# Moving the graph attention of a pass into the pass before it, from the values to the projected sums, in a four-layer tower kernel

## The chip, the cores and the metric

The kernel runs on one core of one Trainium2 chip. The metric is the device time of one execution in microseconds (us), the median of several runs. TensorE is called PE below, its weight loads PEld, VectorE is DVE, ScalarE is ACT, GpSimd is POOL and SyncE is SP.

## The reference, cut to what matters

Eight sequences of 256 tokens go through a token stage and then four layers, each an attention and a feed-forward part; every part gets the layer-normed rows and its result is added to h. The first attention is the one that the change touches. It attends over a fixed graph.

```python
def _L0_attn_ref(x, edge_index, Wq, bq, Wk, bk, Wv, bv, Wo, bo, gamma, beta):
    q = (x @ Wq + bq).reshape(b, n, H, DH)     # H = 8 heads of DH = 8; k and v likewise
...
    mask = jnp.zeros((n, n), bool).at[diag, diag].set(True)
    mask = mask.at[edge_index[0], edge_index[1]].set(True)
    scores = jnp.where(mask[None, None], scores, -jnp.inf)
    w = jax.nn.softmax(scores, axis=-1)
    attended = jnp.einsum('bhnm,bmhd->bnhd', w, v).reshape(b, n, D)
    out = attended @ Wo + bo
    return _layer_norm(out + x, gamma, beta)

h = _L0_tok_ref(x, ...)                       # h depends on the token alone (64 tokens)
h = h + _L0_attn_ref(_layernorm(h), ...)
h = h + _L0_ffn_ref(_layernorm(h), ...)       # top 6 of 64 lattices, "L0_ffn"
h = h + _L1_attn_ref(...); h = h + _L1_ffn_ref(...)
h = h + _L2_attn_ref(...); h = h + _L2_ffn_ref(...)
h = h + _L3_attn_ref(...)                     # one head of 64, not masked
h = h + _L3_ffn_ref(...)                      # rms norm, 4-head attention, router, 8 experts of 170
```

All of it is in fp32 apart from masks and one-hot rows. Since h before the first attention depends on the token alone, the kernel keeps tables with one row per token: `tabs[:, 0]` is h, `tabs[:, 1]` is its layer norm, `score_tab` and `vblk` give scores and values. The attention of a sequence is then made from one-hot rows of its tokens (`hotT`, `hot`) and from counts of allowed edges (`allow`). Nothing in it waits for the layers of the sequence before.

## The kernel before, in words

Each engine has one program, written out by hand in order, and the engines wait for each other by counting semaphores. After a setup (edges into `allow`, token tables, about 60 us) a loop of four passes (`PASSES`) takes two sequences at a time, the chains c = 0 and 1 (`CH`), each of two tiles t of 128 tokens. A pass takes about 269 us. Almost every step is done for chain 0 and then for chain 1, so that one engine works on one chain while the next engine works on the other. PSUM has eight banks, `bank(c, 0)` to `bank(c, 3)` for each chain.

`mm` (line 447) is a product on PE and `turn` (line 451) a transpose through PE. `hold(j, n)` issues n products of the identity with itself into `bank(0, j)`; nobody reads them, and they stand where PE would wait. `features(name, src, rest, busy)` is `hold(rest, busy)` and then a transpose of both chains' rows as soon as `rows_ready` says so; `project` multiplies them with a weight. `nth(n, c)` is 2n+c+1, and `due(s, n, ahead)` adds what the passes before, and `ahead` more, have added to the semaphore s.

A part of the graph attention of pass i+1 is already done in pass i: the tokens and the edge counts in the first layer's second half (`tokens`, `graph_counts`, `graph_penalties`), scores, maximum, shift and exponential around the third layer (`graph_scores`, `graph_max`, `graph_shift`, `graph_exp`). What is left stands at the start of its own pass, in this order:

1. PE: `graph_rows(0)` (four bf16 products for the edges, two products with `tabs` for h and its norm), the last transposes of the pass before (`sequences_out`), `graph_rows(1)`, `hold(6, 3)`.
2. DVE: the last additions of the pass before (line 2068, `closed`), the exponentials times the edges (line 1760, `sm`), copies of h and of its norm (lines 1766 and 1767).
3. PE transposes `sm`, ACT copies it (line 1224, `pT`), PE makes the values, ACT copies them (line 1227), PE turns them back (`a0_av`), DVE divides (lines 1773 and 1777, into `att`).
4. PE turns the result, ACT copies it (line 1152), PE projects it with `L0_Wo`, and `post_norm` adds the norm of h (line 1567), makes the statistics (lines 1521 to 1528), POOL raises the variance to the power -0.5 (line 409), DVE scales (lines 1571 to 1578).
5. `norm_rows("L0_ffn_pre")` and the transposes of its rows `xd` after `hold(0, 25)`.

In the late part of a pass three places matter. In the second layer's feed-forward part (`L2`'s experts) PE has `hold(3, 4)`, and DVE waits for the experts' products before line 1964. In the last layer, after its attention, `features("L3_qkv_in", xc, busy=25)` waits for two norms on DVE and POOL; DVE ropes the projection from line 2005 on. After the 4-head attention PE multiplies with `wo3`, and `features("L3_moe_in", ..., busy=11)` waits for the rows `xd` of an rms norm; `project(..., busy=2)` makes the router's logits, copied in line 1587, and `route`, an exponential and a load of ACT's table for Silu (line 1343) come ahead of the experts' hidden units (line 2054), their transposes and products, and the last copy on ACT (line 1349).

## Time and profile before

| | us |
|---|---|
| runs | 1159.99, 1152.86, 1157.85 |
| median of the runs | 1157.85 |
| the profiled execution, its own time | 1151.06 |
| its span, first to last instruction | 1149.3 |
| PE busy in it | 1059.2 (92%) |
| DVE busy | 770.1 (67%) |
| ACT busy | 519.6 (45%) |
| POOL busy | 152.0 (13%) |
| chain that ended last: PE, DVE, ACT, POOL | 63%, 23%, 6%, 5% |

The profiled execution is 6.8 us under the median of the runs. Busy shares count the `hold` products too, so PE's 92% does not say how much of its work is needed. The granted clock of TensorE over the span is 0.99 of its full 2.4 GHz. A product in fp32 stands in the trace as two records, a transpose or a product in bf16 as one.

### The profile page before, as it was taken

How to read it: one execution, taken by the hardware profiler on the slowest of the kernel's cores; microseconds unless marked ns; L12 is line 12 of the kernel's file. 1: busy time of each engine (PE TensorE's matmuls, PEld its weight loads, DVE VectorE, ACT ScalarE, POOL GpSimd, SP SyncE). 2: the span in 40 equal slices, each digit the busy share in tenths (PEclk: the TensorE clock that was granted, in tenths of full speed). 3: DMA queues.
4: the chain of work that ended last, by engine and by line, in shares of the span. 5: the costliest groups of instructions: out<-in, count | busy, mean ns of one | idle time of the engine just before them, and what ended most of it. 6: DMA issues, size and time to landing. Idle time of an engine off the chain costs nothing.

```text
span 1149.3 us, 20746 instructions
## 1 busy us (share of the span) xinstructions
PE 1059.2 (92%) x7951; PEld 757.5 (66%) x7951; DVE 770.1 (67%) x2902; ACT 519.6 (45%) x1394; POOL 152.0 (13%) x152
## 2 busy tenths in 40 slices
PE   5899899899899999899989989999989989989987
PEld 4767565677658666666657766666756866567764
DVE  7867688555577678665565778665565778844556
ACT  6714289222444259431452439631253428922244
POOL 1000340000001170000001044000100125000010
PEclk9999999999999999999999999999999999999999
DMA  8005000000001300000000500000000400000000
GB/s 228 2 1 116 1 1 2 1 1 1 1 6 40 76 1 2 1 1 1 1 1 6 116 1 1 1 1 1 1 1 6 106 11 1 1 1 1 1 1 5
DMA packets 6718, 21.46 MB, mean 19 GB/s; under 512 B 3474, under 2 KB 4307, under 8 KB 4828
## 3 DMA queue, kind: packets, MB, share of 16 engines
q1 hardware_dynamic: 6620, 20.15, 7.6%
q8 instruction: 62, 1.02, 0.4%
q14 instruction: 36, 0.29, 0.1%
HBM read 19.10 MB, written 1.05 MB: 18 GB/s over the span
## 4 chain that ended last, share of the span: by engine, by line
PE 63%; DVE 23%; ACT 6%; POOL 5%; issue 2%; DMA 1%; SPq 0%; POOLq 0%; DVEq 0%
PE ps L447 47%; PE ps L451 16%; POOL rstd L409 5%; DVE att L2054 2%; DVE parts L1521 2%; ACT pr L1198 2%; DVE qT L2054 1%; ACT pT L1133 1%; DVE xc L1968 1%; DVE mv L1525 1%; DVE xn L1560 1%; DVE att L1839 1%; DMA vecs<-in_vecs 1%; ACT prT L1188 1%; DVE mx L1700 1%
## 5 line engine op out<-in xcount | busy, mean ns | idle before, releaser
L447 PE MATMUL ps<-pack_early 128*128 128x128 f32 x1766 | 229.3, 280 | 0.2
L447 PEld LDWEIGHTS ps<-pack_early 128*128 128x128 f32 x1766 | 211.0, 193 | 11.9 <-issue 10.2
L409 POOL TENSOR_TENSOR rstd<-st,half 128x2 f32<-128x2 f32 x96 | 68.6, 728 | 903.2 <-DVE st L1528 780.8
L1172 ACT ACTIVATE pr<-ps,nb,exs 128x128 f32<-128x128 f32 (+1 forms) x256 | 126.9, 513 | 1.0 <-DVE nb L1628 1.0
L451 PE MATMUL ps<-pack_early,pr 128*128 128x128 f32 x536 | 79.2, 282 | 15.2 <-DVE pr L1638 7.4
L451 PEld LDWEIGHTS ps<-pack_early,pr 128*128 128x128 f32 x536 | 57.2, 141 | 42.5 <-DVE pr L1638 14.3
L1152 ACT ACTIVATE xT<-ps 64x256 f32<-64x256 f32 (+1 forms) x56 | 21.2, 379 | 136.3 <-PE ps L451 136.3
L1621 DVE TENSOR_REDUCE mx<-ps 128x2 f32<-128x256 f32 (+1 forms) x128 | 65.3, 552 | 15.6 <-PE ps L447 14.5
L447 PE MATMUL ps<-pack_late,xT 128*128 128x64 f32 (+4 forms) x288 | 67.3, 368 | 3.9 <-DVE sm L1847 3.7
L1638 DVE TENSOR_SCALAR pr<-pr,rr 128x128 f32<-128x128 f32 (+1 forms) x256 | 64.6, 317 | 2.3
L1243 ACT ACTIVATE zT<-ps 128x512 f32<-128x512 f32 x80 | 44.3, 595 | 39.4 <-PE ps L451 39.4
L1163 ACT ACTIVATE prT<-ps 128x768 f32<-128x768 f32 x64 | 51.9, 812 | 19.7 <-PE ps L451 14.3
L447 PE MATMUL ps<-kT,qT 64*128 64x128 f32 (+1 forms) x512 | 60.3, 355 | 0.0
L447 PEld LDWEIGHTS ps<-pack_late,xT 128*128 128x128 f32 (+1 forms) x288 | 42.4, 203 | 24.8 <-issue 14.3
L1816 DVE TENSOR_TENSOR zb<-xd,sel 128x512 f32<-128x512 f32 x80 | 50.5, 687 | 9.2 <-PE ps L451 9.0
L447 PE MATMUL ps<-prT,vv 128*64 128x256 f32 (+1 forms) x512 | 55.5, 338 | 0.0
L416 POOL TENSOR_TENSOR exs<-qsum,half 128x4 f32<-128x4 f32 (+1 forms) x32 | 51.7, 1644 | 16.2 <-DVE qsum L1854 13.4
L1172 ACT ACTIVATION_READ_ACCUMULATOR pr<-ps,nb,exs 128x1 f32 x256 | 53.3, 208 | 0.0
L447 PE MATMUL ps<-pT,pack_late 128*64 128x256 f32 (+1 forms) x256 | 49.5, 388 | 0.2 <-DVE pT L1892 0.2
L1198 ACT ACTIVATE pr<-ps,nb 128x128 f32<-128x128 f32 (+1 forms) x96 | 39.9, 432 | 18.5 <-DVE nb L1674 11.0
L447 PEld LDWEIGHTS ps<-kT,qT 64*128 64x128 f32 x512 | 34.2, 190 | 20.9 <-issue 20.9
L447 PE MATMUL ps<-w,xT 64*128 64x340 f32 x256 | 42.0, 466 | 6.2 <-DVE att L2054 6.2
(335 smaller groups left out, 1974.3 us busy)
## 6 DMA issues: line engine op xcount, KB each, us to landing
att<-prob_by_expert SPq DMA_DIRECT2D x16, 512.0 KB, 7.9
qT<-prob_by_expert SPq DMA_DIRECT2D x8, 512.0 KB, 13.6
pack_late<-in_late SPq DMA_DIRECT2D x1, 2752.0 KB
pack_early<-in_early SPq DMA_DIRECT2D x1, 704.5 KB, 5.6
w<-in_late SPq DMA_DIRECT2D x2, 340.0 KB
pack_early<-in_early SPq DMA_DIRECT2D x1, 544.0 KB
att<-in_ids SPq DMA_DIRECT2D x1, 512.0 KB
prob_by_expert<-prT SPq DMA_DIRECT2D x4, 128.0 KB, 2.2
```

Source lines behind the costliest of these rows:

```text
L409: nc.gpsimd.tensor_tensor(rstd[c][:, 0:2], st[c][:, 2, 0:2], half[:, 0:1].to_broadcast([P, 2]), ALU.pow).then_inc(rstd_ready, 1)
L416: nc.gpsimd.tensor_tensor(exs[c][:, t, lo:hi], qsum[c][:, t, lo:hi], half[:, 0:1].to_broadcast([P, hi - lo]), ALU.pow).then_inc(scales_rea ...
L447: return nc.tensor.matmul(o, l, r, start=start, stop=stop, **k)
L451: return nc.tensor.transpose(o, i, ident[0:k, 0:k])
L1163: a(prT[c][:], ps[:, 4 * c + 2:4 * c + 4, :].rearrange("p a b -> p (a b)")[:, 0:6 * P], ACT.Copy).then_inc(at_probsT, 1)
L1172: last = a(pr[c][:, 3 * P * e + at:3 * P * e + at + wd], bank(c, e)[:, at:at + wd], ACT.Exp, bias=nb[c][:, 2 * t + e:2 * t + e + 1], scale ...
L1198: last = a(pr[c][:, x:x + wd], bank(c, e)[:, at:at + wd], ACT.Exp, bias=nb[c][:, 2 * t + e:2 * t + e + 1], scale=scale(s, c, e, t), accum_ ...
L1243: a(zT[x % 2][c][:], bank(c, x % 2), ACT.Copy).then_inc(zT_ready, 1)
L1621: last[c] = done(v.tensor_reduce(mx[c][:, 2 * t:2 * t + 2], ps[:, 4 * c:4 * c + 2, at:at + wd], AX.X, ALU.max))
L1638: q = v.tensor_scalar(x, x, rr[c][:, 2 * t + e:2 * t + e + 1], None, ALU.mult)
L1816: v.tensor_tensor(zb[x % 2][c][:].rearrange("p (b a) d -> p b a d", a=2), xd[c][:, t, 0:1, :].unsqueeze(1).to_broadcast([P, 4, 2, D]), by_ ...
L2054: q = v.scalar_tensor_tensor(hid[t][c][:, x * HIDDEN3:(x + 1) * HIDDEN3], bank(c, b)[:, HIDDEN3:2 * HIDDEN3], prob[c][:, t, x:x + 1], th[c ...
```

## The change

In passes 0 to 2 the rest of the graph attention of the next pass is made too, up to the sum that the norm needs: the edges' products in place of `hold(3, 4)` in the second layer's experts, the multiplication by the edges (`graph_weights`) on DVE after the experts' gate, the values (`graph_values`) on PE and ACT in place of `hold(1, 25)` before `features("L3_qkv_in")`, the division (`graph_divided`) on DVE ahead of the roping, and projection and sum (`graph_sums`, `graph_sum`) between the product with `wo3` and the router's rows, in place of `hold(0, 11)`. The norm of h is no longer added by DVE but accumulated in PSUM with the projection: four products with `tabs` for h, four for its norm and four with `L0_Wo`. The next pass begins with the statistics. Pass 0 does all of it in its own beginning, in the new form. The last additions of a pass now use `x3` in place of `h`, since `h` is no longer held.

```diff
+            def graph_edges(c):
                 for t in TILES:
                     for j in TILES:
-                        mm(bank(c, 3)[:, T + t * D:T + (t + 1) * D], allow[:, j, t * P:(t + 1) * P], hot[c][:, j, :],
-                           start=(j == 0), stop=(j == 1))
-                for t in TILES:
-                    last = mm(bank(c, 3)[:, t * P:(t + 1) * P], hotT[c][0:D, t * P:(t + 1) * P],
-                              tabs[:].rearrange("p a b -> p (a b)"))
-                last.then_inc(a0_rows, 1)
+                        last = mm(bank(c, 3)[:, T + t * D:T + (t + 1) * D], allow[:, j, t * P:(t + 1) * P], hot[c][:, j, :],
+                                  start=(j == 0), stop=(j == 1))
+                last.then_inc(a0_edges, 1)
+            def graph_values(ahead):
...
+            def graph_sums(ahead):
+                for c in CH:
+                    pe.wait_ge(a0_out, due(a0_out, c + 1, ahead))
+                    for t in TILES:
+                        last = turn(bank(c, 1)[0:D, t * P:(t + 1) * P], ao[c][:, t, :])
+                    last.then_inc(a0_outT_ps, 1)
+                for c in CH:
+                    for t in TILES:
+                        mm(bank(c, 0)[:, P + t * D:P + (t + 1) * D], hotT[c][0:D, t * P:(t + 1) * P], tabs[:, 0, :])
+                for c in CH:
+                    pe.wait_ge(a0_outT, due(a0_outT, c + 1, ahead))
+                    for t in TILES:
+                        mm(bank(c, 0)[:, t * D:(t + 1) * D], hotT[c][0:D, t * P:(t + 1) * P], tabs[:, 1, :],
+                           start=True, stop=False)
+                        last = mm(bank(c, 0)[:, t * D:(t + 1) * D], xT[c][0:D + 1, t * P:(t + 1) * P], w("L0_Wo"),
+                                  start=False, stop=True)
+                    last.then_inc(a0_sum_ps, 1)
...
-                hold(2 if i == 0 else 6, 16 if i == 0 else 3)
-                if i == 0:
+                    hold(2, 16)
                     pe.wait_ge(folded, 1)
+                    graph_values(0)
+                    hold(0, 3)
+                    graph_sums(0)
+                else:
+                    sequences_out()
                 n = TURN["L0_ffn_in"]
-                hold(0, 25)
+                hold(1, 25)
...
-                hold(3, 4)
+                if i + 1 < PASSES:
+                    for c in CH:
+                        graph_edges(c)
+                else:
+                    hold(3, 4)
...
+                if i + 1 < PASSES:
+                    pe.wait_ge(a0_probs, due(a0_probs, 2, 1))
...
-                features("L3_qkv_in", xc, busy=25)
+                if i + 1 < PASSES:
+                    graph_values(1)
+                features("L3_qkv_in", xc, rest=0, busy=25 if i + 1 == PASSES else 3)
                 project(TURN["L3_qkv_in"], xT, wide("L3_wqkv"))
                 hold(0, 4)
+                if i + 1 < PASSES:
+                    pe.wait_ge(a0_out, due(a0_out, 2, 1))
...
-                features("L3_moe_in", [xd[c][:].rearrange("p t a d -> p t (a d)") for c in CH], P, busy=11)
-                project(TURN["L3_moe_in"], xT2, w("L3_router"), busy=2)
+                if i + 1 < PASSES:
+                    graph_sums(1)
+                features("L3_moe_in", [xd[c][:].rearrange("p t a d -> p t (a d)") for c in CH], P, rest=1, busy=11 if i + 1 == PASSES else 2)
+                project(TURN["L3_moe_in"], xT2, w("L3_router"), busy=2 if i + 1 == PASSES else 0)
                 for y in range(8):
                     for c in CH:
+                        if y == 0 and i + 1 < PASSES:
+                            pe.wait_ge(a0_sum, due(a0_sum, c + 1, 1))
```

On DVE, in its order; `graph_weights`, `graph_divided` and `graph_normed` hold the lines 1760, 1773 to 1777 and 1571 to 1578 of before, with `ao` for `att` and without the addition of line 1573, which `graph_sum` makes:

```diff
+                def graph_sum(ahead):
+                    for c in CH:
+                        dve.wait_ge(a0_sum_ps, due(a0_sum_ps, c + 1, ahead))
+                        done(v.tensor_tensor(sq[c][:], tv(bank(c, 0)[:, P:2 * P]), bcast_heads(vecs[:, 1, :], 2), ALU.add))
+                        v.tensor_copy(xn[c][:], tv(bank(c, 0)[:, 0:P])).then_inc(a0_sum, 1)
+                if i == 0:
+                    graph_weights(0)
+                    graph_divided(0)
+                    graph_sum(0)
+                graph_stats(0)
+                graph_normed(0)
...
+                if i + 1 < PASSES:
+                    graph_weights(1)
                 for c in CH:
                     for t in TILES:
                         dve.wait_ge(f2_y, due(f2_y, 2 * c + t + 1))
...
                     v.tensor_tensor(xc[c][:], x3[c][:], bcast(rstd[c][:, 0:2], D), ALU.mult).then_inc(rows_ready, 1)
+                if i + 1 < PASSES:
+                    graph_divided(1)
...
                     q.then_inc(rows_ready, 1)
+                if i + 1 < PASSES:
+                    graph_sum(1)
-                route(8, 8, 2)
+                route(7, 8, 2)
```

On ACT, `graph_copies(1)` (lines 1224 and 1227 of before) stands ahead of `features("L3_qkv_in")`, and `graph_turned(1)` (the copy of the turned result) ahead of `features("L3_moe_in", P)`. POOL's power for this norm (`graph_rsqrt`) stays at the start of the pass, under a semaphore of its own.

## Rows read from the trace of the kernel before

**Rows 1.** Windows: length, PE, PEld, DVE, ACT, POOL busy, PEclk, DMA share, GB/s.

```profile
611.00:616.00 5.00, 4.87 (x49) 3.85 (x50) 3.54 (x8) 1.75 (x2) 0.00 (x0) 1.00 0.12 26
616.00:621.00 5.00, 4.79 (x48) 3.88 (x48) 1.70 (x9) 1.71 (x5) 0.00 (x0) 1.00 0.00 0
...
586.00:590.00 4.00, 3.10 (x19) 1.76 (x17) 2.93 (x32) 2.30 (x6) 0.00 (x0) 1.00 0.02 4
```

**Rows 2.** Chain of work that ended last, around the third pass's start: start us, us.

```profile
599.11 3.01 PE ps L451 x24
...
611.83 1.14 DVE sm L1760
...
621.01 0.52 DVE parts L1521 x4
```

**Rows 3.** Timeline, same boundary: start, us, operation, count, idle before and releaser.

```profile
610.12 0.38 ACT L1349 ACTIVATE xT<-ps 128x256 f32<-128x256 f32 x1 [2.16 <-PE ps L447]
...
610.87 0.44 PE L451 MATMUL ps<-pack_early,xT 128*128 128x128 f32 x2
...
611.35 0.49 DVE L2068 TENSOR_TENSOR pack_early<-h,ps 128x128 f32<-128x128 f32 x2 [3.12 <-PE ps L451]
...
620.47 5.66 PEld L447 LDWEIGHTS ps<-pack_early 128*128 128x128 f32 x50
...
626.59 0.20 PEld L451 LDWEIGHTS ps<-pack_early,xd 128*128 128x128 f32 x2 [0.46 <-DVE xd L1560]
```

**Rows 4.** Timeline, POOL alone, around the same boundary.

```profile
621.96 1.79 POOL L409 TENSOR_TENSOR rstd<-st,half 128x2 f32<-128x2 f32 x2 [38.31 <-DVE st L1528]
625.21 1.37 POOL L409 TENSOR_TENSOR rstd<-st,half 128x2 f32<-128x2 f32 x2 [1.46 <-DVE st L1528]
```

**Rows 5.** Timeline, experts of the second layer, second pass.

```profile
526.70 0.69 DVE L1964 TENSOR_TENSOR zb<-ps,sel 128x512 f32<-128x512 f32 x1 [7.26 <-PE ps L447]
```

**Rows 6.** Timeline, wait for the last layer's first rows, second pass.

```profile
553.42 5.66 PEld L447 LDWEIGHTS ps<-pack_early 128*128 128x128 f32 x50
...
559.47 0.14 PEld L451 LDWEIGHTS ps<-pack_early,xc 128*64 128x64 f32 x2 [0.38 <-DVE xc L1998]
...
559.79 0.29 DVE L1998 TENSOR_TENSOR xc<-x,rstd 128x128 f32<-128x128 f32 x1 [0.37 <-POOL rstd L409]
...
561.10 0.22 DVE L2005 COPY v<-ps 128x64 f32<-128x64 f32 x1 [1.01 <-PE ps L447]
```

**Rows 7.** Timeline, values and division where they stand now, third pass.

```profile
613.01 0.86 PEld L451 LDWEIGHTS ps<-pack_early,sm 128*128 128x128 f32 x8 [0.28 <-DVE sm L1760]
...
617.80 0.75 PEld L447 LDWEIGHTS ps<-pack_early 128*128 128x128 f32 x6
617.89 0.26 DVE L1773 RECIPROCAL rr<-ps 128x16 f32<-128x16 f32 x1 [3.01 <-PE ps L451]
...
618.74 0.36 DVE L1777 TENSOR_TENSOR att<-ps,rr 128x64 f32<-128x64 f32 x2
...
619.47 1.07 PEld L447 LDWEIGHTS ps<-pack_early,xT 65*128 65x128 f32 x8 [0.18 <-ACT xT L1152]
```

**Rows 8.** Timeline, wait for the router's rows, second pass.

```profile
580.79 2.54 PEld L447 LDWEIGHTS ps<-pack_early 128*128 128x128 f32 x22
...
584.22 0.20 PEld L451 LDWEIGHTS ps<-pack_early,xd 128*128 128x128 f32 x2 [0.46 <-DVE xd L2024]
...
584.69 0.38 ACT L1152 ACTIVATE xT<-ps 128x256 f32<-128x256 f32 x1 [0.28 <-PE ps L451]
...
586.12 0.18 DVE L1587 COPY lg<-ps 128x16 f32<-128x16 f32 x1 [0.27 <-PE ps L447]
```

**Rows 9.** Timeline, start of pass 0.

```profile
68.43 0.52 PEld L447 LDWEIGHTS ps<-tabs,hotT 64*128 64x128 f32 x4
...
70.39 2.33 DVE L1760 TENSOR_TENSOR sm<-sm,ps 128x1024 f32<-128x1024 f32 x2
...
73.11 1.78 PEld L451 LDWEIGHTS ps<-pack_early,sm 128*128 128x128 f32 x16
```

More of the change, by code:

```diff
@@ L283, in build @@
         proj_ready = sem("projection_ready")
-        a0_counts, a0_rows, a0_pen, a0_scores, a0_max, a0_exp, a0_probs, a0_probsT_ps, a0_probsT, a0_avT_ps, a0_avT, a0_av = [
-            sem("a0_" + n) for n in ("counts", "rows", "pen", "scores", "max", "exp", "probs", "probsT_ps", "probsT", "avT_ps", "avT", "av")]
+        a0_counts, a0_edges, a0_pen, a0_scores, a0_max, a0_exp, a0_probs, a0_probsT_ps, a0_probsT, a0_avT_ps, a0_avT, a0_av = [
+            sem("a0_" + n) for n in ("counts", "edges", "pen", "scores", "max", "exp", "probs", "probsT_ps", "probsT", "avT_ps", "avT", "av")]
+        a0_out, a0_outT_ps, a0_outT, a0_sum_ps, a0_sum, a0_var, a0_rstd = [
+            sem("a0_" + n) for n in ("out", "outT_ps", "outT", "sum_ps", "sum", "var", "rstd")]
         shifted = sem("logits_shifted")
@@ L805, in _ @@
                 for c in CH:
-                    pe.wait_ge(a0_avT, due(a0_avT, c + 1))
+                    pe.wait_ge(a0_avT, due(a0_avT, c + 1, ahead))
                     for t in TILES:
-                        last = turn(bank(c, 2)[:, T + t * P:T + (t + 1) * P], xT2[c][:, t * P:(t + 1) * P])
+                        last = turn(bank(c, 1)[:, T + t * P:T + (t + 1) * P], xT2[c][:, t * P:(t + 1) * P])
                     last.then_inc(a0_av, 1)
-                features("L0_attn_out", [att[c][:, :, 0:D] for c in CH], busy=3)
@@ L1774, in _, with graph_centred, graph_scaled @@
+                def graph_centred(c):
+                    for t in TILES:
+                        last[c] = done(v.scalar_tensor_tensor(xc[c][:, t, :], xn[c][:, t, :], mv[c][:, t, 0:1], vecs[:, 0, :],
+                                                              ALU.subtract, ALU.mult))
+                def graph_scaled(ahead, c):
+                    dve.wait_ge(a0_rstd, due(a0_rstd, c + 1, ahead))
                     after(last[c])
                     for t in TILES:
-                        x = slice(4 * t, 4 * t + 4)
```

155 lines of the change are left out of this document (93 added, 62 removed), and 2 rows, old and new, of the table A_PASS.

## The prediction, made before the changed kernel was seen

> **What bounds the kernel now.** The shares of busy time come first: PE is at 92%, but part of that is `hold`, which nobody reads, so the share alone settles nothing. The chain that ended last is the view to trust. It goes through every engine in turn, 63% PE and 23% DVE, and at the start of a pass it shows a long ladder of short steps. In the third pass it stands at the multiplication by the edges at 611.83 and reaches the statistics of the first norm at 621.01 [rows 2]: 9.18 us in which the only work is the rest of the graph attention. The starts of the second and fourth pass have the same 9.18 us. In the windows over this stretch PE seems full, 4.87 and 4.79 of 5.00 us, while DVE has 3.54 and 1.70 and ACT 1.75 and 1.71 [rows 1]; much of PE's part is again `hold`. The stretch is bound by hand-overs between engines, and nothing beside it needs its time.
>
> **What goes away at a boundary.** At the end of a pass ACT's last copy is ready at 610.12 + 0.38 = 610.50, but PE turns it only at 610.87, behind the first `graph_rows` [rows 3]. With `sequences_out` alone in that place it starts at about 610.54, so 0.33 us earlier. The two last additions on DVE come that much earlier, and the statistics follow right behind them instead of the edges' multiplication: 0.33 + 9.18 = 9.51 us. What is late next is the chain of norms itself, which is unchanged. Two things in it could get in the way. PE's `hold(1, 25)` lasts 5.66 us and in before ends at 626.13, 0.46 us ahead of the rows it waits for at 626.59 [rows 3]; moved with its predecessor it would start at about 610.8 and end at 616.4, with the rows due at 617.1, so it stays out of the way. And POOL: its two powers take 1.79 us in this norm and 1.37 us in the next [rows 4], where DVE stands still; after the change DVE has four operations beside them instead of six, since the addition of line 1573 has moved. I take 0.2 us of gain, between 0 (nothing changes) and 0.42 (1.79 - 1.37), nearer the middle because DVE's scaling of chain 0 still overlaps the second power. Nothing on SP's queue is moved: the store of the result and the table's stores and loads keep their order and only start earlier with the chain. POOL's queue keeps its order as well.
>
> The GPSIMD Engine Reference of the Trainium skill (Key points) says why: POOL shares its SBUF interfaces with VectorE and contends with instructions that have two SBUF inputs. By that rule alone the two removed additions give back the whole difference, and the sum would be 0.2 us a pass better than mine.
>
> **The edges and the multiplication by them.** `hold(3, 4)`, eight records or about 0.9 us by the 50 in 5.66 us [rows 3], becomes eight bf16 records, which I put at no more than those. They wait for nothing, and PE waits behind them for DVE anyway: no cost. The multiplication goes to DVE, where before line 1964 it sits idle for 7.26 us [rows 5]; it costs two times 1.14 [rows 2], 2.3 us, and starts as the idle time starts. If that cover were gone it would cost 2.3 us a pass. The wait for `a0_probs` on PE, with the last layer's first holds behind it, is met some 10 us before PE comes there.
>
> **The values.** Where they stand now, PE needs from 613.01 to 617.80 + 0.75 = 618.55 for transposes, values, the turning back and a `hold` of 3, waits for ACT included: 5.54 us [rows 7]. Their new place is that of 25 holds, 553.42 to 559.08, ahead of rows that PE gets at 559.47 [rows 6]. Put in there, they end at 553.42 + 5.54 = 558.96: 0.5 us to spare. ACT idles there, and DVE and POOL are busy with the norms that set the end. Cost 0, at most 0.5 us if PE or ACT takes 1 us longer than now; there is no gain to be had, since the rows come when they come.
>
> **The division.** It is put on DVE after line 1998, and the roping at line 2005 with all of the 4-head attention is queued behind it. It lasts from 617.89 to 618.74 + 0.36 = 619.10, 1.21 us [rows 7]. DVE can begin it at about 560.0, as the last operation at 559.79 is let go, and the roping starts at 561.10 after an idle time of 1.01 us [rows 6]. 560.0 + 1.2 = 561.2: 0.1 us on the path, with bounds 0 and 0.25. PE's new wait for `a0_out` comes behind `hold(0, 4)`, when the division is over.
>
> **The sums.** This is the one place where the moved work doesn't fit. PE has 580.79 to 584.22 there, the holds being 2.54 us of it [rows 8]. `graph_sums` is four transposes (four times 0.107, as 0.86 us for eight [rows 7]), then four products for h, four for its norm and four with `L0_Wo`. A product of this width is two records, and eight such records take 1.07 us [rows 7]. The sum is 0.43 + 3 x 1.07 = 3.64 us; I take 3.5, for the eight products with `tabs` have a narrower weight (0.52 for four records [rows 9], 1.04 for eight). From 580.8 that is 584.3, and the `hold` of 2 adds 0.43: 584.75. The transposes of both chains then follow each other, 0.21 each, chain 1's at 584.96 instead of 584.22. But PE's two holds inside `project` are gone, so that from there ACT's second copy sets the pace: before it started at 584.69, 0.47 after the transposes, and would now at about 585.5, ending at 585.9. Chain 0's two products run from 585.65 to 586.1, chain 1's to 586.6 with 0.1 to 0.15 of latency, and line 1587, at 586.12 in before [rows 8], comes at about 586.7. Delay 0.6 us. Bounds: 0.3, if the weights load in 0.107 as the holds do, and 2.0, if nearly all of 3.5 + 0.43 - 2.54 = 1.4 us stays and ACT or DVE adds the rest of a hand-over. All that follows, router, exponential, ACT's table, experts, is queued behind it and moves with it. DVE's `graph_sum`, four operations of about 0.2, falls into DVE's wait for the router's logits, 1 us at least, and its semaphore is there before PE asks at y = 0.
>
> **Pass 0** keeps everything in its own path. PE is behind its holds there: without two times 0.64 us of `tabs` products in the old `graph_rows` (0.52 and the gap [rows 9]) the 16 holds end at 71.8 instead of 73.11, and the first chain's edges' multiplication, begun at 70.39, is over at 71.6 [rows 9], so 1.3 us is gained. In return PE has the products for h and the norm between transposes and projection, eight of 0.27, less the 0.2 us that it waited for ACT: 1.95 us more. DVE's extra operation adds 0.2. Together 0.85, and I take +0.8, between -0.4 (DVE's removed additions in the norm count in full) and +1.9 (the 1.3 us don't come).
>
> **The sum.** A boundary: 9.51 + 0.2 - 0.1 - 0.6 = 9.0 us, three times 27.0. Less 0.8 in pass 0: 26.2 us. The profiled execution would go from 1151.06 to 1124.9 (span 1123.1), and the median of runs, 6.8 us above it, from 1157.85 to 1131.6. Ends: 3 x (9.51 + 0.42 - 0.3) + 0.4 = 29.3 gives 1128.6; 3 x (9.51 - 0.25 - 0.5 - 2.0) - 1.9 = 18.4 gives 1139.5.
>
> **Rivals.**
> *The moved work stays exposed in its new places* (12%). If PE doesn't get ahead at both waits, some 1.5 us at the values and 2 us at the sums come onto the path a pass, and the division follows late. 3 x (9.7 - 3.5) - 0.8 = 17.8 us, 1140. For it: the spare time at the values is only 0.5 us and none is left at the sums. Against it: every duration used is that of the same instruction in the same trace.
> *It doesn't do what it says* (3%). If one of the added waits is met only late (the PE wait for `a0_sum`, or DVE's for `a0_av` ahead of the roping), the ladder of 9.2 us is not hidden but stands elsewhere: 9.51 - 9.2 leaves 0.3 us a pass, less 0.8: no change, 1158. The order of steps above speaks against it.
> *TensorE's clock falls to its lower level* (2%), the case on the slow side. The holds that keep the array busy go, and products that wait for ACT take their place. Where would that decide? Where would that decide? From the experts' transposes at 599.11 [rows 2] to the last ones, 610.87 + 0.44 [rows 3], 12.2 us of the chain are PE's; at 1.2 instead of 2.4 GHz they alone take 12.2 us more, above the 9.0 that a boundary gives, so the change loses as soon as the lower clock covers over 9 us of PE's chain a pass. The price, with these alone, is 3 x (12.2 - 9.0) + 0.8 = 10.4 us, 1168. Against it: the same values with the same gaps ran at a granted clock of 1.00 at the boundary, as did 586 to 590, where PE was busy for 3.10 of 4.00 us [rows 1]. The page TensorE: Matmul & The Clock Gate of the Trainium skill (HAM oscillation — how this bites in real kernels) warns of idle gaps in PE; the holes left here, about 1 us each, did not lower the clock in this trace.
>
> **How the numbers follow.** My forecast and its neighbours within the ends have 83%, the rivals 12, 3 and 2. The likeliest gives 1131.6. The range is 1126 to 1139.5: the ends of the costs, and below them 2.5 us for the scatter of a median, since the three runs lie 7 us apart; the first rival is partly in it. About 1%, 12 us, is what a measurement of this kernel can tell from none: faster by over 1% needs 12 us of gain, which the forecast and the first rival give, 0.94; same 0.03, the second rival; slower 0.03, for the clock and what I don't see.
>
> **What the profile after would show.** The statistics straight behind line 2068's additions at three boundaries and a pass of about 260 us, not 269. In the late part of passes 0 to 2: DVE's idle time before the experts' products cut to some 5 us; PE reaching the last layer's first rows before they are ready; the roping 0.1 us later against line 1998; no hold left to speak of ahead of the router's rows and the logits' copy 0.6 us later against the rms norm; POOL's two powers at about 1.6 us. A granted clock of 1.00 throughout. I would be wrong if PE is seen waiting at one of the four new waits, if the sums' products take more than 0.134 a record, or if the clock in the windows from 553 on falls.

## The result, and the profile after

| | before | after |
|---|---|---|
| runs, us | 1159.99, 1152.86, 1157.85, 1158.32 | 1146.24, 1137.05, 1145.46, 1142.13 |
| median | 1158.09 | 1143.8 |
| ratio of the runs | | 0.9896, 95% interval 0.9857 to 0.9935 |
| profiled execution | 1151.06 | 1146.24 |
| its span, granted clock | 1149.3, 0.990 | 1144.2, 0.964 |

The change gains 14.3 us in the medians, about 1%. Forecast were 26.2. The time, 1143.8, lies above the upper end of the range, 1139.5: **the prediction was wrong**. The two profiled executions stand only 5.1 us apart, because that of before lies 6.8 us under the median of the runs shown ahead of the prediction and that of after 2.4 us above its own median. So stages are compared below, not totals.

TensorE's clock in the page of the profile after, in 40 equal slices of the span. In before each of the 40 digits is a 9:

```profile
PEclk9989999999989979999989999999989998999999
```

Six slices of 28.6 us are at 0.7 or 0.8 now. The next table cuts a pass by the first start of certain operations, named by their lines in after, and gives the time between two of them, in passes 0 to 2 (of the first row, at the three boundaries).

| stage, us | before | after | forecast for one |
|---|---|---|---|
| last additions of a pass (L2171) to ACT's copy of the next pass's transposed rows (L1284) | 16.68, 16.68, 16.68 | 7.17, 7.18, 7.12 | -9.38 |
| first hidden unit (L2157) to the last additions | 21.45, 21.46, 21.46 | 21.29, 21.14, 21.12 | -0.33 |
| experts of `L2` with the edges' products (L2043 to L2091) | 40.67, 40.67, 40.67 | 40.67, 42.35, 42.32 | 0 |
| from there to the additions behind `wo3` (L2119): values, division | 24.25, 24.25, 24.25 | 24.25, 24.25, 24.25 | +0.1 |
| from there to the first hidden unit (L2157): sums | 9.40, 9.39, 9.39 | 13.06, 13.48, 13.31 | +0.6 |
| pass 0, from 60 us to L1284 | 27.78 | 30.12 | +0.8 |

By this table the three boundaries give 28.6 us and 0.8 more before the additions, the sums take back 11.7, the experts 3.3 and pass 0 2.3: 12.0 us of gain. What lies between these stages, the attention of `L1` above all, is 7.0 us longer in after's profiled execution (12.0 - 7.0 = 5.0, the difference of the spans to 0.1); it is taken up under "What stays open".

**The boundary** in the timeline after (start, us, engine, operation, count, idle before and releaser). It answers to [rows 3] and [rows 4]:

```profile
615.18 0.38 ACT L1403 ACTIVATE xT<-ps 128x256 f32<-128x256 f32 x1 [2.16 <-PE ps L457]
615.62 0.20 PEld L461 LDWEIGHTS ps<-pack_early,xT 128*128 128x128 f32 x2 [0.94 <-ACT xT L1403]
...
615.78 5.66 PEld L457 LDWEIGHTS ps<-pack_early 128*128 128x128 f32 x50
...
616.09 0.49 DVE L2171 TENSOR_TENSOR pack_early<-x,ps 128x128 f32<-128x128 f32 x2 [2.81 <-PE ps L461]
616.50 0.60 DVE L1844 BATCH_NORM_STATS2 parts<-xn 128x6 f32<-128x64 f32 x4
...
617.52 1.46 POOL L430 TENSOR_TENSOR rstd<-st,half 128x2 f32<-128x2 f32 x2 [32.91 <-DVE st L1852]
...
621.83 0.20 PEld L461 LDWEIGHTS ps<-pack_early,xd 128*128 128x128 f32 x2 [0.39 <-DVE xd L1614]
```

PE turns ACT's copy 0.06 us after it is ready (615.56 to 615.62), where it was 0.37 in before. The statistics follow the additions after 0.41 us, where it was 9.66 in before [rows 2, 3]. PE's 25 holds end at 621.44, 0.39 us ahead of the rows, and POOL's powers take 1.46 instead of 1.79.

**The values** in the timeline after, to be held against [rows 6]:

```profile
554.45 1.92 PE L461 MATMUL ps<-pack_early,sm 128*128 128x128 f32 x16
...
559.05 0.75 PEld L457 LDWEIGHTS ps<-pack_early 128*128 128x128 f32 x6
...
560.44 0.14 PEld L461 LDWEIGHTS ps<-pack_early,xc 128*64 128x64 f32 x2 [0.64 <-DVE xc L2097]
...
560.97 0.25 DVE L1824 RECIPROCAL rr<-ps 128x16 f32<-128x16 f32 x1
...
562.08 0.21 DVE L2106 COPY v<-ps 128x64 f32<-128x64 f32 x1
```

PE is through at 559.80 (559.05 + 0.75) and waits 0.64 us for the rows, as it waited 0.38 before. The four operations of the division lie between 560.97 and 562.16, and the roping starts at 562.08, 1.64 us behind the rows' transposes, where it was 1.63 before (559.47 to 561.10). Both moves are free.

**The sums**, PE alone in the second pass. They answer to [rows 8]:

```profile
582.35 1.32 PE L457 MATMUL ps<-tabs,hotT 64*128 64x64 f32 x10
583.60 0.43 PE L457 MATMUL ps<-pack_early,xT 65*128 65x64 f32 x2
583.97 0.43 PE L457 MATMUL ps<-tabs,hotT 64*128 64x64 f32 x2
584.33 0.62 PE L457 MATMUL ps<-pack_early,xT 65*128 65x64 f32 x2
584.88 0.69 PE L457 MATMUL ps<-tabs,hotT 64*128 64x64 f32 x2
...
587.21 1.17 PE L457 MATMUL ps<-pack_early 128*128 128x128 f32 x4
588.17 1.06 PE L461 MATMUL ps<-pack_early,xd 128*128 128x128 f32 x4
589.28 1.66 PE L457 MATMUL ps<-pack_late,xT 64*128 64x8 f32 x7
```

Two things stand in these rows. Where the weight changes between 64 and 65 rows, the next product starts 0.37 us later (583.60 to 583.97). From 582.35 to 583.60 there are five products and one such change in 1.25 us, which leaves 0.22 for a product without a change and 0.15 for the change. And from 584.3 everything takes longer: 0.61 from one product to the next, 0.96 for the hold of two that takes 0.50 elsewhere. The windows over it, over the same place in the first and third pass, over the experts of the second pass and over pass 0's start, show why (length, PE, PEld, DVE, ACT, POOL busy, PEclk, DMA share, GB/s):

```profile
77.00:82.00 5.00, 5.00 (x28) 4.38 (x27) 1.07 (x6) 0.16 (x1) 0.00 (x0) 0.73 0.00 0
82.00:87.00 5.00, 5.00 (x29) 5.00 (x29) 4.12 (x30) 0.00 (x0) 2.70 (x4) 0.59 0.00 0
...
318.00:325.00 7.00, 6.95 (x27) 4.81 (x27) 3.67 (x35) 3.17 (x7) 0.00 (x0) 0.50 0.00 0
516.00:520.00 4.00, 3.85 (x9) 2.75 (x10) 3.79 (x14) 0.00 (x0) 0.00 (x0) 0.57 0.00 0
581.50:584.00 2.50, 2.50 (x21) 2.17 (x21) 1.55 (x9) 0.65 (x2) 0.75 (x2) 1.00 0.00 0
584.00:588.00 4.00, 4.00 (x17) 3.46 (x17) 1.83 (x8) 0.00 (x0) 0.61 (x1) 0.55 0.00 0
...
850.00:857.00 7.00, 6.95 (x28) 5.26 (x29) 3.32 (x34) 2.62 (x6) 0.00 (x0) 0.50 0.00 0
```

TensorE's clock is at its lower level, 1.2 GHz, behind the sums of every pass, and PE was busy without a pause when it fell. In before the clock over the router's stage is 1.00.

**The experts' first products**, second pass, the first fence from after and the second from before:

```profile
515.15 0.41 PE L457 MATMUL ps<-hot,allow 128*128 128x64 bf16 x8
...
516.15 3.67 PE L457 MATMUL ps<-pT,pack_late 128*128 128x256 f32 x8 [0.60 <-DVE pT L2043]
```

```profile
515.86 1.16 PE L447 MATMUL ps<-pack_early 128*128 128x128 f32 x8
...
516.86 1.99 PE L447 MATMUL ps<-pT,pack_late 128*128 128x256 f32 x8
```

### The profile page after: what moved, and what is told of

It is laid out like the page before. It is cut to its first block, busy times and chain, and to the rows that moved or that the text cites. A ratio compares the mean times of both kernels' runs of the same rounds, so it can differ in the third digit from the quotient of the medians.

```text
span 1144.2 us, 20281 instructions
## 1 busy us (share of the span) xinstructions
PE 1057.1 (92%) x7725; PEld 753.7 (66%) x7725; DVE 766.3 (67%) x2886; ACT 519.4 (45%) x1394; POOL 150.2 (13%) x152
## 4 chain that ended last, share of the span: by engine, by line
PE 65%; DVE 22%; ACT 6%; POOL 4%; issue 2%; DMA 1%; SPq 0%; POOLq 0%; DVEq 0%
PE ps L457 50%; PE ps L461 15%; POOL rstd L412 4%; DVE att L2157 2%; ACT pr L1240 2%; DVE qT L2157 1%; DVE parts L1575 1%; ACT pT L1175 1%; DVE xc L2067 1%; DVE xn L1614 1%; DMA vecs<-in_vecs 1%; DVE att L1936 1%; DVE mv L1579 1%; ACT prT L1230 1%; DVE mx L1754 1%
## 5 line engine op out<-in xcount | busy, mean ns | idle before, releaser
L457 PE MATMUL ps<-pack_early 128*128 128x128 f32 x1508 | 203.0, 285 | 0.2
L457 PEld LDWEIGHTS ps<-pack_early 128*128 128x128 f32 x1508 | 186.1, 197 | 12.4 <-issue 10.9
L412 POOL TENSOR_TENSOR rstd<-st,half 128x2 f32<-128x2 f32 x88 | 61.0, 708 | 759.3 <-DVE st L1582 636.9
L1194 ACT ACTIVATE xT<-ps 64x256 f32<-64x256 f32 (+1 forms) x48 | 18.2, 379 | 118.6 <-PE ps L461 118.4
L457 PEld LDWEIGHTS ps<-pack_late,xT 128*128 128x128 f32 (+1 forms) x288 | 45.1, 217 | 25.6 <-issue 13.8
L457 PE MATMUL ps<-pT,pack_late 128*64 128x256 f32 (+1 forms) x256 | 54.0, 412 | 1.9 <-DVE pT L2043 1.8
L457 PE MATMUL ps<-w,xT 64*128 64x340 f32 x256 | 46.5, 505 | 1.5 <-DVE att L2157 1.5
```

The costliest lines, as they stand in the source:

```text
L412: nc.gpsimd.tensor_tensor(rstd[c][:, 0:2], st[c][:, 2, 0:2], half[:, 0:1].to_broadcast([P, 2]), ALU.pow).then_inc(rstd_ready, 1)
L457: return nc.tensor.matmul(o, l, r, start=start, stop=stop, **k)
```

## The experiments

All are compared with the kernel before on the same chip. The changed kernel was not run again beside them, so a difference between its ratio and that of an experiment compares two sets of runs; the stages of the profiles say more. "Router stage" is the stage of the sums in the table above. The theory after the result was: the new narrow products bring TensorE's clock down, and the slow clock, not their number, makes the loss. Its rival: the loss is work at full clock that the new place can't hide.

**1. Holds between the narrow products.** One product of the identity behind each of the twelve.

```diff
                         mm(bank(c, 0)[:, P + t * D:P + (t + 1) * D], hotT[c]..., tabs[:, 0, :])
+                        hold(3, ahead)
```

> The changed kernel with one full product of the identity (128 rows, 128 columns) behind each of the 12 narrow products of graph_sums in passes 0 to 2. In the changed kernel the router stage, from line 2119 (the addition behind wo3) to the experts' first units on DVE, takes 13.1 to 13.5 us against 9.4 before, and the granted clock is 0.5 in it. Theory A (the narrow products, 64 columns and 64 or 65 rows, are too little work for the array and let the clock fall): the clock stays at 1.00 in the stage, and what is lost is only PE's time, 12 x 0.21 = 2.6 us more products at the full clock, so 9.4 + 0.7 + 2.6 = 12.7 us a stage, and the experts' products behind it run at full speed. Theory B (the clock falls for what stands before the sums, in the 4-head attention, or by chance): it falls as before, and the stage takes 13.3 + 2 x 2.6 = 18 us.

Ratio 0.9915 (0.9882 to 0.9947), median 1146.0. Router stage 18.87, 14.98, 14.98. The profiled execution took 1160.85 us and the other three 1142 to 1149, so this trace is read for its stages alone, not for its total. The rows of the second pass, where the clock is at its upper level:

```profile
592.00:601.00 9.00, 9.00 (x60) 7.42 (x58) 3.22 (x15) 0.65 (x2) 1.36 (x2) 1.00 0.00 0
```

```profile
595.49 0.43 PE L457 MATMUL ps<-tabs,hotT 64*128 64x64 f32 x2
595.85 0.49 PE L457 MATMUL ps<-pack_early 128*128 128x128 f32 x2
596.18 0.33 PE L457 MATMUL ps<-pack_early,xT 65*128 65x64 f32 x2
596.35 0.44 PE L457 MATMUL ps<-pack_early 128*128 128x128 f32 x2
```

With full-sized products in between the clock stays at 1.00 in two passes of three; in the first one it falls. It costs more than it brings: a `tabs` product and its hold take 0.78 us (594.71 to 595.49), a product with 65 rows and the hold ahead of it 0.50 (595.85 to 596.35). Both are of the same sizes, but the first pair changes between 64 and 128 rows twice: 0.14 us a change, close to the 0.15 above. The 12.7 of the first theory was 2.3 too low, as these changes were not priced. The change of rows costs something at full clock too, which is for the rival in part.

**2. The same sums from fewer, wider products.** h and its norm come from one product with both tables, 128 columns, and the projection is accumulated on the second half: 16 records for 24, one change of weight rows among them for seven.

```diff
-                        mm(bank(c, 0)[:, P + t * D:P + (t + 1) * D], hotT[c]..., tabs[:, 0, :])
+                        mm(bank(c, 0)[:, t * P:(t + 1) * P], hotT[c]..., tabs[:].rearrange("p a b -> p (a b)"),
+                           start=(t == 0), stop=False)
...
-                        mm(bank(c, 0)[:, t * D:(t + 1) * D], hotT[c]..., tabs[:, 1, :], start=True, stop=False)
-                        last = mm(bank(c, 0)[:, t * D:(t + 1) * D], xT[c]..., w("L0_Wo"), start=False, stop=True)
+                        last = mm(bank(c, 0)[:, t * P + D:(t + 1) * P], xT[c]..., w("L0_Wo"), start=False, stop=(t == 1))
```

> The changed kernel with h and its norm from one product of 128 columns a tile, and the projection accumulated on the second half: 8 products in graph_sums, not 12, so 16 records and not 24. By the rows of before two such products take 0.64 us, four 1.28, against 2.1 for eight narrow ones: 0.8 us less of PE. Theory A: with wider products and room for the holds to begin earlier the clock stays up, and the router stage falls from 13.3 to about 9.4 us, some 12 us over three passes and 0.8 in pass 0. Theory B: the clock still falls and only 0.8 to 1.6 us a pass come back, 3 to 5 us in all.

Median **1123.28** (1122.6 to 1130.86), ratio 0.9744 (0.9712 to 0.9777). Router stage 9.13 in all three passes, 0.27 below before. PE in the second pass, and the windows over it and the third pass's:

```profile
571.12 1.16 PE L457 MATMUL ps<-tabs,hotT 64*128 64x128 f32 x8
572.21 1.10 PE L457 MATMUL ps<-pack_early,xT 65*128 65x64 f32 x8
573.15 0.66 PE L457 MATMUL ps<-pack_early 128*128 128x128 f32 x4
573.65 0.75 PE L461 MATMUL ps<-pack_early,xd 128*128 128x128 f32 x4
574.51 0.94 PE L457 MATMUL ps<-pack_late,xT 64*128 64x8 f32 x7
```

```profile
570.30:573.00 2.70, 2.70 (x23) 2.38 (x23) 1.75 (x10) 0.65 (x2) 0.97 (x2) 1.00 0.00 0
...
834.00:838.00 4.00, 4.00 (x17) 2.23 (x14) 3.05 (x31) 2.68 (x6) 0.00 (x0) 0.61 0.00 0
```

From the first product of the sums to the hold it is 2.03 us, where the changed kernel has 4.86. The start of pass 0 is shorter as well: from the first multiplication by the edges to ACT's copy it takes 17.16 us (before 17.39, after 21.17). The third pass has a short fall, which comes when the logits are done and costs nothing: the stage is 9.13 there too.

**3. Two holds ahead of the edges' products** in the experts of `L2`.

```diff
                 if i + 1 < PASSES:
+                    hold(3, 2)
                     for c in CH:
                         graph_edges(c)
```

> The changed kernel with hold(3, 2) ahead of the eight bf16 products for the edges in the second layer's experts, where hold(3, 4) was removed. In passes 1 and 2 of the changed kernel the experts' first products there took 3.67 us instead of 1.99, at a granted clock of 0.5. If the missing holds let the clock fall, both dips go and 3.4 us come back, none in pass 0. If the dips there are a matter of where a pass falls against the chip's own time, as two of the dips in the first layer's attention in the kernel before, they stay or appear elsewhere, and the time stays within 1 us. The router stage keeps 13.3 us by either.

Ratio 0.9852 (0.9825 to 0.988), median 1137.77. The experts' stage is 40.67, 40.66, 40.67, where the changed kernel has 42.35 and 42.32 in its second and third pass. The window over the experts' first products:

```profile
517.00:520.00 3.00, 3.00 (x12) 2.03 (x12) 2.43 (x3) 0.20 (x1) 0.00 (x0) 1.00 0.00 0
```

The router stage is as long as ever (12.84, 13.71, 13.55). The eight bf16 records take 0.41 us where the eight holds took 1.16, and PE then waits 0.60 us for DVE's multiplication (line 2043). One profile with two falls against one without would prove little, as the fall isn't there in every pass without holds either. All fourteen profiled executions of this document together say more: the stage takes 42.3 us in 4 of the 21 passes that have the edges' products and no holds there, and 40.7 in all 35 that have holds. So the missing holds make the fall possible; what decides in which pass it comes was not found.

**4. The sums back at the start of their own pass**, as narrow products, the 11 and 2 holds back in their old places; values and division stay where the change put them.

```diff
                     sequences_out()
+                    graph_sums(0)
...
-                if i + 1 < PASSES:
-                    graph_sums(1)
```

> The changed kernel without its last part: projection and sum (graph_sums, the copy of the turned result, graph_sum) stand at the start of their own pass again, behind sequences_out, and the 11 and 2 holds are back before the router's rows. Edges, values and division stay in the pass before. The router stage should be back at 9.4 us (3 x 3.9 = 11.7 us less). At the start of a pass two transposes, a copy, 24 records and DVE's four operations come onto the path, some 3.7 to 4.2 us at the full clock. Theory A (moving the sums is what lost the time, by the clock): about the same time as the changed kernel or 1 us less, unless the narrow products let the clock fall there too, with the norm's stage at 0.5: then up to 3 us more a pass. Theory B (the sums are harmless and the clock falls for other reasons): the stage keeps 13 us, and the kernel is 11 us slower than the changed one.

Median 1148.25, ratio 0.9946 (0.9931 to 0.9962). The router stage is 9.40 in every pass, and the start of a pass 12.26, 13.67, 13.77 instead of 7.12 to 7.18. So the move of the narrow sums saves 5.1 to 6.6 us at the start of a pass, for the 3.7 to 4.1 that it costs at the router. The fall of the clock moves along with the products:

```profile
350.00:354.00 4.00, 4.00 (x26) 4.00 (x26) 3.60 (x28) 0.00 (x0) 1.66 (x3) 0.65 0.01 4
610.00:614.00 4.00, 4.00 (x24) 3.34 (x22) 0.97 (x4) 0.65 (x2) 0.00 (x0) 0.77 0.18 37
614.00:620.00 6.00, 6.00 (x31) 5.74 (x31) 3.84 (x28) 0.00 (x0) 1.46 (x2) 0.58 0.00 0
```

**5. The same with the wide products** of the second experiment: what the move of the sums is worth if the clock isn't in it.

```diff
                     sequences_out()
+                    graph_sums(0)
...
-                if i + 1 < PASSES:
-                    graph_sum(1)
```

> e2_wide with projection and sum at the start of their own pass again, behind the last transposes, and the old holds before the router's rows: what the last part of the move is worth when the products are wide. The stage of the router 9.4 us instead of 9.13; at the start of a pass two transposes, a copy, eight products (about 2.3 us) and DVE's operations, 3.5 to 4.2 us more than 7.12 if the clock stays, so 11 to 13 us over three passes slower than e2_wide, 1135. If wide products at the start of a pass let the clock fall as the narrow ones did in e4_sums_back (12.3 to 13.8 us there), 1140 or more.

Median 1132.77, ratio 0.981 (0.9778 to 0.9843). Start of a pass 9.68, 9.72, 9.68, with the clock at 1.00; router stage 9.40. Against experiment 2 (7.12 and 9.13) the move of the sums is thus worth 2.56 us at the start and 0.27 at the router, 8.5 us in three passes, less than the 11 to 13 I expected.

**6. Twelve narrow products, not alternating**: four for h, four for its norm, then four with `L0_Wo`. Nothing but the order differs from the changed kernel.

```diff
+                for c in CH:
+                    for t in TILES:
+                        mm(bank(c, 0)[:, t * D:(t + 1) * D], hotT[c]..., tabs[:, 1, :], start=(t == 0), stop=False)
                 for c in CH:
                     pe.wait_ge(a0_outT, due(a0_outT, c + 1, ahead))
                     for t in TILES:
-                        mm(bank(c, 0)[:, t * D:(t + 1) * D], hotT[c]..., tabs[:, 1, :], start=True, stop=False)
```

> The changed kernel with the same 12 narrow products in graph_sums in another order: four for h, four for the norm (all with 64 rows of weights), then four with L0_Wo (65 rows), so that products of 64 and 65 rows no longer alternate. In e1_interleaved, where the clock stayed at 1.00 in passes 1 and 2, each change of the rows cost about 0.1 us (a product and the next begin 0.36 to 0.39 us apart, 0.27 without), 0.8 us for the eight changes of the changed kernel. If narrow products as such let the clock fall, it still falls in the router stage and only the 0.8 us and what goes with it come back: 12 us a stage. If it is the alternation with its gaps, the clock stays at 1.00 and the stage takes about 10 us.

Median 1128.84, ratio 0.9798 (0.9761 to 0.9835). Router stage 12.20, 10.11, 10.08. The windows over the first and the second pass:

```profile
312.00:323.00 11.00, 10.96 (x46) 8.55 (x46) 6.22 (x44) 3.62 (x8) 0.62 (x1) 0.53 0.00 0
578.00:583.00 5.00, 5.00 (x24) 3.61 (x26) 3.07 (x33) 2.41 (x6) 0.00 (x0) 0.66 0.00 0
```

Against the changed kernel it is 11 us by the ratios (0.9798 for 0.9896). Of that 7.5 us stand in the router stage of the profiled executions: some 2.7 for six changes of rows less in each pass, the other 5 for a clock that is low for less time in the second and third. Another 3.3 are the falls in the experts of `L2`, which this profile doesn't have and which the order isn't shown to bear on. At the router the clock still falls in every pass, in the second and third only some 2 us behind the sums. At the start of pass 0, where the alternating products bring it down in all four profiles that have them, it doesn't fall behind the ordered ones, and that start takes 18.04 us for 21.17 to 21.26.

**7. The kernel before, with the narrow products in place of the 11 holds.** Nothing is moved; their result goes where the holds' went and nobody reads it.

```diff
+                for x in range(12 if i + 1 < PASSES else 0):
+                    if x < 4 or x % 2 == 0:
+                        mm(bank(0, 0)[:, 0:D], hotT[0][0:D, 0:P], tabs[:, 0, :])
+                    else:
+                        mm(bank(0, 0)[:, 0:D], xT[0][0:D + 1, 0:P], w("L0_Wo"))
-                features("L3_moe_in", [...], P, busy=11)
+                features("L3_moe_in", [...], P, busy=11 if i + 1 == PASSES else 0)
```

> The kernel before, with nothing moved: only the 11 holds before the router's rows are replaced in passes 0 to 2 by 12 products of the shapes and in the order of graph_sums, into a bank that nobody reads (four of 64 rows, then eight alternating 64 and 65 rows, all of 64 columns). If these products bring the clock down, the granted clock falls to 0.5 in the router stage of the three passes and the stage goes from 9.4 to 12 or 13 us, the kernel some 8 to 11 us slower than before. If the fall in the changed kernel needs anything else of the change (fewer holds at other places, the transposes, the waits for ACT), the clock stays at 1.00 and the stage takes 0.7 us more, 2 us in all.

Ratio 1.0054 (1.003 to 1.0078), half a per cent slower. Router stage 12.90, 10.79, 10.85 for 9.40, with the clock down in each pass:

```profile
313.00:318.00 5.00, 5.00 (x20) 4.30 (x20) 0.96 (x4) 0.77 (x2) 0.64 (x1) 0.50 0.00 0
...
589.00:597.00 8.00, 8.00 (x34) 5.67 (x34) 4.97 (x38) 3.59 (x9) 0.00 (x0) 0.57 0.01 3
```

This settles that these products alone bring the clock down, with none of the waits and semaphores of the change. In the 23 passes of all profiles that have the old holds at this place the clock never falls in the stage.

**8 and 9. Which side of the product is it?** As in 7, with twelve products of the identity's 128 rows and 64 columns, and with twelve of 64 rows and 128 columns.

```diff
+                    mm(bank(0, 0)[:, 0:D], ident[:], ident[:, 0:D])
```

> The kernel before, with its 11 holds ahead of the router's rows replaced in passes 0 to 2 by twelve products of the identity (128 rows of weight) with its own first 64 columns. Router stage in before 9.40. If it is the few moving columns that bring TensorE's clock down: granted clock 0.5 in this stage and 10.5 to 13 us, total 1 to 3 us a pass more. If it is the 64 or 65 rows of the weight: clock 1.00 and 9.4 to 9.6, total unchanged.

```diff
+                    mm(bank(0, 0)[:, 0:P], hotT[0][0:D, 0:P], tabs[:].rearrange("p a b -> p (a b)"))
```

> The kernel before, with its 11 holds ahead of the router's rows replaced in passes 0 to 2 by twelve products of a one-hot weight (64 rows) with both tables (128 columns). If it is the columns: clock 1.00, stage 9.4 to 9.6. If it is the rows of the weight: clock 0.5 and 10.5 to 13.

Ratios 1.002 (0.9989 to 1.0051) and 1.0004 (0.9973 to 1.0034). The router stage is 9.40, 9.39, 9.40 and 9.41, 9.41, 9.40, with the clock at 1.00. The windows behind the products, of the one kernel and of the other:

```profile
312.00:315.00 3.00, 2.77 (x23) 2.41 (x24) 1.03 (x7) 0.77 (x2) 0.34 (x1) 1.00 0.00 0
...
587.00:592.80 5.80, 4.88 (x32) 3.42 (x32) 3.11 (x33) 2.90 (x7) 0.00 (x0) 1.00 0.01 3
```

```profile
311.00:314.00 3.00, 3.00 (x25) 2.54 (x25) 1.03 (x9) 0.77 (x2) 0.14 (x1) 1.00 0.00 0
```

Neither half of my question is right alone: few columns don't do it with a full weight, nor few rows with full columns. Only products small on both sides did: with them the clock falls in the router stage in 12 passes of 12 (the changed kernel, experiments 3, 6 and 7), with the wide sums in 2 of 12, both as the logits are done. The twelve with 128 rows and 64 columns took 2.84 us at full clock, and left PE idle 0.23 us behind them, without a fall.

**10 to 12. The fastest kernels.** The wide products of experiment 2 together with the two holds of experiment 3 (10), then experiment 2 once more (11) and 10 once more (12), these two side by side on one chip.

> Both mends together: products of 128 columns for h and its norm (as in e2_wide) and hold(3, 2) ahead of the edges' products (as in e3_edge_hold). If the two act each in its own place, the experts' first products of the second layer stay at 1.99 us in every pass, the router stage at 9.13 us, and the time is that of e2_wide or 1 us less, about 1122.

> The changed kernel with h and its norm from one product of 128 columns, once more, beside the next one on the same chip: ratio to before 0.974 as the first time, within 0.004.

> The same with two holds ahead of the edges' products. If the hold keeps the clock up in the second layer's experts, as it did with the narrow sums, 1.5 us a pass under the one without in two passes: 0.002 to 0.003 lower in ratio. If the rest of the clock's dips only moves about: no difference.

| | median (runs), us | ratio to before |
|---|---|---|
| wide sums, experiment 2 | 1123.28 (1122.6 to 1130.86) | 0.9744 (0.9712 to 0.9777) |
| wide sums, 11 | 1125.19 (1122.81 to 1126.91) | 0.9763 (0.973 to 0.9796) |
| wide sums and two holds, 10 | 1127.07 (1126.31 to 1129.53) | 0.9776 (0.9752 to 0.9799) |
| wide sums and two holds, 12 | 1123.72 (1123.38 to 1126.75) | 0.9757 (0.9726 to 0.9789) |

The wide sums repeat: 28 to 31 us under before. With the two holds the time is the same within the scatter. The experts' stage falls into the low clock once without them in run 11 (42.33 in the second pass, 40.68 elsewhere) and never with them (40.70 at most), 1.6 us, which is less than the runs scatter. In the profiled executions of 10 and 12 the setup lasts some 4 us longer (the first multiplication by the edges starts at 73.40 and 72.63 us, at 68.96 in 11), and what made it longer was not found; from there the start of pass 0 takes 17.10 to 17.16 us in all of them.

## Why the prediction was wrong

**The boundary: right.** Forecast were 0.33 + 9.18 + 0.2 = 9.71 us; the two stages give 9.50 to 9.56 and 0.16 to 0.34, together 29.4 us for 29.1. POOL's two powers gained 0.33 where I took 0.2 (1.79 us with the two additions on DVE beside them, 1.46 without). The Trainium skill's GPSIMD Engine Reference (Key points) names contention with VectorE's instructions that have two SBUF inputs, and the trace agrees. That the rule gives back the whole 0.42 was read into it: other such instructions of DVE stay beside the powers.

**Values and division: right.** Forecast 0 and 0.1; measured 0.00 in all three passes. The 0.5 us that I had to spare at the values were 0.64.

**The sums ("Delay 0.6 us"): this step failed.** Measured 3.7, 4.1 and 3.9 us a pass, 11.7 instead of 1.8. That PE's products don't fit ahead of the rows and all that follows moves was right. The size was not, as the sum left out what a change of weight rows costs and took the clock as full; the rows of the second pass take the two apart. The twelve products take 4.86 us (582.35 to 587.21) and were put at 3.1 (3.5 less the transposes), for the rows used were of products that all had the same number of weight rows. Seven changes of rows at 0.15 (0.37 less 0.22) are 1.0. The last five products take 2.88 us (584.33 to 587.21) where five of 0.37 make 1.85: 1.0 us for the clock. Behind it the lower clock adds 0.46 in the hold (0.96 less 0.50), 0.25 in the transposes (588.17 to 589.28, against 573.65 to 574.51 in experiment 2) and 0.6 in the logits (589.28 to 590.58, against 574.51 to 575.20): 1.3 us. That makes 0.6 + 1.0 + 1.0 + 1.3 = 3.9 for the 4.1 measured. My upper bound, 2.0, covered more work at full clock, and would have held the first two terms. It did not hold the clock. Two of the signs that I had named for being wrong are there: the products take 4.86 us for 24 records, 0.20 each and not 0.134, and the clock falls. Experiment 2 shows what the place is worth if the work suits it: -0.27 instead of +3.9.

**The edges ("no cost"): failed in two passes of three.** 1.7 and 1.6 us, the experts' first products at the lower clock (eight records in 3.67 us, 1.99 before). I asked only whether PE had to wait there anyway, and not what its work before the wait did. Experiment 3 is without these 3.3 us in its stages; by the ratios it is about 5 us under the changed kernel (0.9852 for 0.9896), but the intervals overlap. The count of passes given there ties the falls to the missing holds, and leaves open why they come in some passes alone.

**Pass 0 (+0.8): failed by the clock.** The table has +2.3, outside the bounds of -0.4 to +1.9, and even that flatters the change, since what stands ahead of pass 0's own work is 1.4 us shorter in after's profile. The first multiplication by the edges (line 1815, 1760 in before) starts at 68.95 us for 70.39 in before [rows 9]; in the other profiles with the old setup and pass 0 (experiments 7 to 9) it starts at 68.23 to 70.31. From it to ACT's copy it is 21.17 us for 17.39, +3.8. The same alternating narrow products stand behind it, and the clock at 0.73 and 0.59 until 87 us. Where the clock stays up the forecast nearly holds: 18.04 us with the narrow products in the order of experiment 6, +0.65. With wide ones it is 17.16, -0.2.

**The sum of the steps.** 26.2 us were forecast. From them go 9.9 at the sums, 3.3 at the edges and 1.5 in pass 0; 0.6 come in at the boundary and the division. That gives 12.0, for 14.3 in the medians.

**The rival of the clock** was given 2%, and it is what happened, at another place and for another reason. I had put it at the experts' products at half clock, 12.2 us a pass and a loss; the fall came at the router, lasted about 10 us and cost some 2.3 (1.0 + 1.3) a pass. I looked for gaps in PE, as the Trainium skill's page TensorE: Matmul & The Clock Gate (HAM oscillation — how this bites in real kernels) names idle time as what brings the clock down. By that rule the sums were safe, as PE has no gap there. The measurement decides: PE was busy for 4.00 of 4.00 us from 584 to 588, at a clock of 0.55, and experiment 7 gets the fall by a change of the products alone. That 586 to 590 was at 1.00 in before [rows 1] spoke for holds, which the change took away, and not for narrow products. I gave the rival of work left exposed 12% and 1140, nearer to the time than my forecast. It is half of what happened: at the sums PE isn't ahead of the rows, and by the first two terms above 1.6 us would lie on the path there at full clock too, but at the values nothing is exposed, and the larger part of the loss is the clock's, of which this rival says nothing. That its time is the nearest is in part luck.

**What stays open.** In after's profiled execution the clock is also at 0.54 from 416 to 431 us and at 0.62 from 948 to 957, in the attention of `L1`. The second fence has the falls of before there, which are shorter:

```profile
416.00:431.00 15.00, 15.00 (x76) 11.27 (x75) 7.32 (x28) 8.36 (x29) 10.63 (x6) 0.54 0.01 2
948.00:957.00 9.00, 9.00 (x52) 7.52 (x49) 4.07 (x15) 5.31 (x19) 8.94 (x6) 0.62 0.00 1
```

```profile
152.00:157.00 5.00, 5.00 (x30) 3.69 (x30) 2.40 (x10) 3.10 (x14) 5.00 (x3) 0.66 0.00 2
422.00:426.00 4.00, 4.00 (x23) 3.31 (x24) 1.91 (x8) 3.18 (x14) 4.00 (x3) 0.57 0.00 0
```

That attention, from DVE's copy of its values (line 1924) to ACT's copy of its last result (line 1329), took 73.1 to 80.3 us a pass over all kernels here, also in those with no change near it (75.9, 80.2, 74.7 and 77.1 us in experiment 8). It is 5.2 us longer in after's profile than in before's, most of the 7.0 that lie between the stages of the table. That such falls also make most of the scatter of a kernel's runs would fit, and isn't shown, as each kernel has one profile. What decides whether one is short or long was not found. Nor was the alternation of 64 and 65 rows tried with full-sized products, so how much of the fall it has for itself, beside the size of the products, is open; experiment 6 says that the clock falls without it, but later.

## What to carry to other kernels

Work moved into the place of filler products on TensorE must be judged by what it does to the clock, too: work that is small in rows and in columns can bring it down though the engine never stops, and the price is then paid by everything behind it. Make the moved products wide, one for two where both use the same weight, group those with the same number of weight rows, and look at the granted clock in windows of a few microseconds, as the 40 slices of the profile's page show little of it. Ask of each edit that is put at "no cost" what the engine will have done just before the next piece of the critical path, and not only whether it is free.

## What was not expected of the hardware

- Twelve fp32 products with a weight of 64 or 65 rows and 64 moving columns, back to back, were followed by a clock of 0.50 in all three passes (experiment 7); twelve of 128 rows and 64 columns (2.84 us) or of 64 rows and 128 columns (2.94 us) were not. At full clock the narrow ones are no shorter: in experiment 6 the twelve take 2.86 us.
- A product after one with another number of weight rows, 64 against 65, starts 0.15 us later at full clock (0.37 for 0.22). The Trainium skill's page TensorEngine Tiling (Array Packing), Key Properties, says that a change of the tiling mode drains the engine; that 64 and 65 rows are two such modes would fit the rows, and no run here shows it.
